# Two transformer layers on one core: fills, layer norms and half of the NaN guards on other engines, products of zeros in TensorE's waits, and a new order of the steps

## The chip, the core and the metric

The kernel runs on one core of one Trainium2 chip. A core has five engines that run at the same time and meet at semaphores: TensorE (PE in the rows; its weight loads are PEld), VectorE (DVE), ScalarE (ACT), GpSimd (POOL) and SyncE (SP), and 16 DMA engines that move data between the chip's memory and the core's. The metric is the device time of one execution, in microseconds. The kernel before takes 377.43 us, the median of two runs (376.54 and 378.33). Times inside an execution come from one profiled execution of that kernel.

## The reference

Input x has 2 batch rows of 512 tokens with 128 features; the context has 77 tokens per batch row. All of it is fp32.

```
x += cross_attention0(layernorm(x), ctx)        # 16 heads of 8; 512 queries, 77 keys; output projection
x += experts0(layernorm(x))                     # router, top 2 of 8, square(relu(h @ w1)) @ w2, hidden 256
d  = layernorm(x)                               # n2
q, k, v = d @ Wq.T + bq, ctx @ Wk.T + bk, ctx @ Wv.T + bv
qk = where(isnan(q.k), -inf, q.k);  a = softmax(qk);  a = where(isnan(a), 0, a)
x += layernorm(a @ where(isnan(v), 0, v) + d) * gamma + beta
s  = layernorm(x)                               # n4
q, k, v = rope(s @ Wq), rope(s @ Wk_c @ Wk), s @ Wv_c @ Wv     # self-attention, 512 x 512, 16 heads
y  = rmsnorm(s + softmax(q.k / sqrt(8)) @ v @ Wo)
x += rmsnorm(y + swiglu(y @ Win) @ Wout + sum over top 2 of 4 experts of the chosen group)
```

## The kernel before, in words

Everything stays in the core's memory between the first loads and the two stores. X holds tokens on partitions (four tiles of 128 x 128 per batch row), XT the same with features on partitions.

**Steps and their order.** The program is one list of named steps, `ORDER`, written out by hand (line 52). Each engine's part walks down that list and issues what the step asks of it (`for step in schedule`), behind semaphore waits. So the place of a step in the list is its place in every engine's queue, DMA issues of SP (`FILL`, stacks) and of ACT (`LOAD`) included. The steps, with layer, batch row b and head group or tile behind the name:

- `STAT`, `NORM`: mean and variance on VectorE (n0 before layer 0's attention, n1 before its experts, n2, n3 and n4 around layer 1, r1 and r2 at the end). Of a layer norm (kinds that begin with n) VectorE computes the negated mean and variance + eps (lines 935, 936), GpSimd the power -0.5 and the product of both, `shift` (L471, called at 475 and 478), and ScalarE writes XN as scale x X + shift, four instructions (L791). `XT` transposes XN on TensorE (L567), ScalarE copies it out (L783).
- `QS`, `CKV`, `KP`: query and key projections (L553). For layer 2 they are rotated, on VectorE, with the sum and the split there too; a switch `SUM_ON_POOL`, False, would put this on GpSimd (line 505). Each result is split into three bf16 parts (high, middle, low), and SP stacks these on partitions by six DMAs (L426) into qT, kT or kTc, so that one 64-deep bf16 product gives a score at fp32 precision. Two of eight slots of each stack are filled beforehand with zeros or ones (`FILL`, L411), one of them takes the row of maxima.
- `SMAX`: scores of a head pair, of which VectorE takes the maximum (L1031 for the 77-key layers 0 and 1, L1027 for layer 2). `MCH` and `MTR` split the maxima, transpose them and stack them as a row of the queries, so that a second product gives scores less maximum.
- `ST`: that second product, with keys on partitions (77 x 1024 or 128 x 1024), and the exponential on ScalarE (L837). In layer 1 a guard follows: maximum with 0 over the same 77 x 1024, on GpSimd (L503), for all sixteen. `PV`: the product with the values, whose last column of ones gives the sum; `OC`, `OTR`: the group is copied, transposed and divided (L1077 and on). `OP`: output projection.
- `RT`, `RTE`: router. `FH`: hidden layer of one expert (four products of 512 columns), relu on ScalarE (L873) and the square, on ScalarE for odd experts (the set `ACT_SQUARES`) and on VectorE for even ones (L918). `FY`: output of two experts, accumulated on VectorE (L1189). `KVW`, `VP`, `Z1`, `FIN1`, `ZQ`: products of key and value weights, values of layer 2, the residual steps around layer 1, and zeroing of a slot.
- `GT`, `GTE`, `GH`, `SO`, `RO`, `OUT`: gates, hidden layers, shared and routed experts of the last network, and the store.

**Buffers of products.** PSUM holds three buffers `pairs_ps` of 2 x 512, one `misc_ps` and one `out_ps`. Small steps go to misc_ps, unless `BORROWING` lists them: then they take a turn of pairs_ps.

**Start.** GpSimd sets `zeros` and `ones` (lines 524 to 527; `ones` is multiplied by a column of the constants that is 1 on three partitions in eight, "three"), then blanks of the values and of the maxima (lines 528 to 538) and, after `NORM n0 1`, of V. TensorE's first instruction waits for the constants.

**Sizes of the transfers.** x 2 x 256 KB, constants 72.5, first weights (wa) 336, rows 128 and 384, f0 (router and first expert weights) 1028, f0y (second ones) 1024, wb (layer 1 and 2 weights) 640, trig 512, f1 1669; a fill 2 x 128 KB for queries or keys and 2 x 40 KB for the context; a stack six times 128 KB, for the context six times 40 KB.

## Time and profile before

| | us | share of the span |
|---|---|---|
| median of 2 runs | 377.43 | |
| the profiled execution, its own time | 378.17 | |
| its span | 376.40 | |
| TensorE busy | 287.2 | 76% |
| VectorE busy | 260.4 | 69% |
| ScalarE busy | 163.6 | 43% |
| GpSimd busy | 77.1 | 20% |

The span runs from the first to the last instruction; an execution's own time is 1.77 us longer. A row of the timeline gives start, duration, engine, line, operation, output <- inputs, partitions x elements and how often it stands in a run, and in brackets the idle time before it and what ended that. Rows of stages give the length of a stretch and each engine's busy time in it; PEclk is TensorE's granted clock as a share of the full 2.4 GHz (1.2 GHz is 0.50), a mean over the stretch.

Landmarks of the program in that execution: the first score product starts at 24.92, the first expert product (`FH 0 0`) at 62.33, batch row 0's expert products end at 91.48, those of batch row 1 end at 151.50; the second layer-1 score stage runs from 169.28, the first maximum of layer 2 is at 191.18, its last at 295.86, and TensorE's last product ends at 366.92.

### The profile page before, as it was taken

The page shows a single profiled execution, that of the slowest core. Times are in us where ns is not written, and L with a number is a line of the kernel's source. Part 1 is how long each engine was busy: PE and PEld are TensorE (multiplying, and loading weights), DVE is VectorE, ACT ScalarE, POOL GpSimd, SP SyncE. Part 2 cuts the span into 40 slices and gives each one's busy share as a digit, 9 for nine tenths or more (in the row PEclk, how much of TensorE's full clock was granted, in tenths as well). Part 3 has the DMA queues.
Part 4 walks back from the last instruction along what each step waited for, and adds up shares of the span by engine and source line. Part 5 has one row for each costly group of instructions (what it writes and reads, how often), then busy time and mean ns, then how long its engine had stood idle before and what let it go on. Part 6 is the DMA issues. An engine that isn't in the chain of part 4 may idle for free.

```text
span 376.4 us, 4711 instructions
## 1 busy us (share of the span) xinstructions
PE 287.2 (76%) x1678; PEld 130.3 (35%) x1678; DVE 260.4 (69%) x653; ACT 163.6 (43%) x210; POOL 77.1 (20%) x67
## 2 busy tenths in 40 slices
PE   1624988998659999328158986958799999999990
PEld 1212343767334837104011221412122233644640
DVE  4548434755474748856979879888999544488885
ACT  1500758543524474122024287423777998201200
POOL 6710001000210588320039904000000010010001
PEclk9999999999968999855855589895999999999997
DMA  6990001000231000030410013050000000000000
GB/s 206 256 265 24 1 23 42 3 0 1 72 82 41 3 0 2 0 85 2 126 55 0 9 26 157 11 160 7 2 7 2 7 2 0 1 2 0 28 1 28
DMA packets 13447, 16.33 MB, mean 43 GB/s; under 512 B 3568, under 2 KB 12016, under 8 KB 13040
## 3 DMA queue, kind: packets, MB, share of 16 engines
q1 hardware_dynamic: 12560, 10.65, 11.0%
q10 hardware_dynamic: 864, 5.38, 4.3%
q8 instruction: 13, 0.21, 0.2%
q14 instruction: 10, 0.08, 0.1%
HBM read 6.46 MB, written 0.52 MB: 19 GB/s over the span
## 4 chain that ended last, share of the span: by engine, by line
PE 47%; DVE 22%; ACT 10%; issue 9%; DMA 6%; POOL 3%; SPq 3%; POOLq 0%; DVEq 0%; ACTq 0%
PE pairs_ps L553 31%; DVE mx L1027 10%; PE out_ps L553 9%; ACT pT L837 4%; DMA qT<-qpl 4%; DVE mx L1031 3%; SPq L426 3%; PE misc_ps L567 2%; PE misc_ps L553 2%; DMA qT<-mpl 2%; ACT XN L791 2%; DVE turned L918 1%; ACT oT L857 1%; POOL rstd L471 1%; PE misc_ps L704 1%
## 5 line engine op out<-in xcount | busy, mean ns | idle before, releaser
L837 ACT ACTIVATE pT<-pairs_ps 128x1024 f32<-128x1024 f32 (+1 forms) x96 | 94.0, 1026 | 73.4 <-PE pairs_ps L553 73.0
L1027 DVE TENSOR_REDUCE mx<-pairs_ps 128x2 f32<-128x1024 f32 x64 | 74.3, 1216 | 3.6 <-PE pairs_ps L553 3.1
L471 POOL TENSOR_TENSOR rstd<-var,consts 128x4 f32<-128x4 f32 x14 | 14.2, 1018 | 236.8 <-DVE var L939 133.9
L553 PE MATMUL pairs_ps<-experts,hid 128*128 128x128 f32 (+1 forms) x352 | 61.9, 334 | 0.0
L503 POOL TENSOR_SCALAR pT<-pT 77x1024 f32<-77x1024 f32 x16 | 44.0, 2765 | 47.0 <-ACT pT L837 47.0
L553 PEld LDWEIGHTS pairs_ps<-experts,hid 128*128 128x128 f32 x352 | 44.9, 192 | 16.2 <-issue 16.2
L553 PE MATMUL pairs_ps<-XT,experts 128*128 128x512 f32 x96 | 45.6, 619 | 0.3 <-ACT XT L783 0.2
L553 PE MATMUL pairs_ps<-kT,qT 64*128 64x512 bf16 x128 | 28.8, 479 | 7.8 <-DVE rest L918 2.3
L553 PE MATMUL out_ps<-pT,V 128*32 128x512 f32 x256 | 34.1, 617 | 0.1
L1031 DVE TENSOR_REDUCE mx<-pairs_ps 128x8 f32<-128x616 f32 x32 | 23.4, 792 | 13.5 <-PE pairs_ps L553 13.5
L553 PE MATMUL pairs_ps<-qT,kT 64*128 64x512 bf16 x128 | 24.3, 405 | 6.3 <-DVE mx L1027 3.4
L553 PE MATMUL pairs_ps<-kTc,qT 64*128 64x77 bf16 x256 | 12.5, 256 | 20.1 <-DMA qT<-qpl 16.5
L553 PEld LDWEIGHTS pairs_ps<-XT,experts 128*128 128x128 f32 x96 | 18.0, 197 | 20.8 <-issue 20.8
L553 PE MATMUL out_ps<-pT,Vc 77*32 77x512 f32 x128 | 23.1, 766 | 1.5 <-ACT pT L837 1.2
L1189 DVE SCALAR_TENSOR_TENSOR X<-pairs_ps,gw,X 128x128 f32<-128x128 f32 x64 | 18.0, 344 | 9.0 <-PE pairs_ps L553 8.6
L873 ACT ACTIVATE relu<-pairs_ps 128x1024 f32<-128x1024 f32 x16 | 16.3, 1021 | 16.3 <-PE pairs_ps L553 16.3
L791 ACT ACTIVATE XN<-X,shift,rstd 128x128 f32<-128x128 f32 x32 | 13.2, 484 | 20.8 <-POOL shift L471 20.8
L918 DVE TENSOR_TENSOR hid<-relu 128x1024 f32<-128x1024 f32 x8 | 9.8, 1225 | 17.5 <-ACT relu L873 17.4
L1189 DVE SCALAR_TENSOR_TENSOR ACC<-pairs_ps,gw,ACC 128x128 f32<-128x128 f32 x64 | 19.5, 346 | 2.9 <-PE pairs_ps L553 2.0
L553 PEld LDWEIGHTS pairs_ps<-kTc,qT 64*128 64x128 bf16 x256 | 8.6, 128 | 31.1 <-DMA qT<-qpl 19.8
L553 PE MATMUL pairs_ps<-qT,kTc 64*77 64x512 bf16 x64 | 15.4, 517 | 3.8 <-DMA qT<-mpl 2.2
L553 PEld LDWEIGHTS pairs_ps<-kT,qT 64*128 64x128 bf16 x128 | 6.1, 100 | 31.9 <-DVE mx L1027 13.3
(168 smaller groups left out, 300.9 us busy)
## 6 DMA issues: line engine op xcount, KB each, us to landing
...
```

Of the source, the lines that this page charges most:

```text
L426: sp.dma_start(slot(to, s, width), planes[part][:, :]).then_inc(landed, 16)
L471: return pool.tensor_tensor(out, a, c, op)
L503: pool.tensor_scalar(heads, heads, 0.0, None, ALU.max).then_inc(done["GUARD"], 1)
L553: return nc.tensor.matmul(out, lhsT, rhs, start=start, stop=stop)
L567: last = nc.tensor.transpose(small_ps(step)[:, t * P:(t + 1) * P], source[kind][b][:, t, :], ident)
L791: ins = nc.scalar.activation(dst[b][:, t, :], src[b][:, t, :], ACT.Identity, bias=shift[b][:, t:t + 1], scale=rstd[b][:, t:t + 1])
L837: nc.scalar.activation(pT[n % PT_BUFS][0:rows_, 2 * (p % 2):2 * (p % 2) + 2, :], pair_ps(step)[0:rows_, :, :], ACT.Exp, scale=SCALE[layer] ...
L873: first = nc.scalar.activation(relu[n % 2][:, :], src, ACT.Relu).then_inc(pairs.read_sem(step), 1)
L918: return V_.tensor_tensor(out, a, c, op)
L1027: V_.tensor_reduce(mx[k][:, t, :, p % n], ps[:, :, :], AX.X, ALU.max).then_inc(pairs.read_sem(step), 1)
L1031: V_.tensor_reduce(dst, src, AX.X, ALU.max).then_inc(pairs.read_sem(step), 1)
L1189: return V_.scalar_tensor_tensor(out=acc[:, t, :], in0=src, scalar=w, in1=acc[:, t, :], op0=ALU.mult, op1=ALU.add)
```

## The change

- A new `ORDER` and a new `BORROWING`. Both batch rows' layer-0 attention and experts now stand together ahead of layer 1; the first fills and loads stand in another order (f0y and wb later, rows and trig first); layer 1's values and guards stand later.
- `ACT_SQUARES` holds all sixteen experts.
- Eight of the sixteen guards of layer 1 (odd head pairs) are on VectorE (`DVE_GUARDS`).
- Layer norms are written by VectorE, (X - mean) x rstd in one instruction per tile; `nmean` and `shift` are gone, and with them GpSimd's second step and ScalarE's four instructions.
- `ones` is built by memsets alone, without the constants; blanks of V stand at GpSimd's start, those of Vc and mcat at VectorE's.
- TensorE gets products of `zeros` and `ones` (bf16, 512 columns) that nobody reads: 8 at the start (`FIRST_PRODUCTS`), 93 ahead of 40 steps into misc_ps once its last content is read (`MISC_PLACES`), 101 ahead of 21 steps into the buffer that the step itself will overwrite (`OWN_PLACES`).

The diff, cut to its core:

```diff
 ORDER = """
-    LOAD f0, FILL c0, LOAD f0y, STAT n0 0, FILL q1, FILL q0, STAT n0 1, CKV 0, NORM n0 0, XT n0 0, NORM n0 1, QS 0 0,
-    XT n0 1, QS 0 1, SMAX 0 0 0 0, SMAX 0 0 1 0, SMAX 0 0 2 0, FILL k0, LOAD wb, SMAX 0 0 3 0, SMAX 0 0 4 0,
...
+    LOAD rows, LOAD f0, FILL q0, LOAD trig, STAT n0 0, FILL k1, NORM n0 0, FILL c0, STAT n0 1, CKV 0, NORM n0 1,
+    XT n0 0, QS 0 0, XT n0 1, QS 0 1, SMAX 0 0 0 0, SMAX 0 0 1 0, SMAX 0 0 2 0, LOAD f0y, SMAX 0 0 3 0, SMAX 0 0 4 0,
...
-ACT_SQUARES = {("FH", b, e) for b in range(B) for e in range(1, E, 2)}
+ACT_SQUARES = {("FH", b, e) for b in range(B) for e in range(E)}
...
+DVE_GUARDS = {("ST", 1, b, p, 0) for b in range(B) for p in range(1, HP, 2)}
+MISC_PLACES = """
+    SMAX 0 1 6 0 1, ST 0 0 3 0 1, ST 0 1 3 0 1, ST 1 0 3 0 6, PV 1 0 1 0 1, SMAX 1 1 6 0 3, SMAX 1 1 7 0 5,
...
+OWN_PLACES = """
+    CKV 0 18, QS 0 0 3, XT n0 1 2, SMAX 0 0 0 0 10, MTR 0 0 0 5, MTR 0 1 0 1, OTR 0 0 2 1, MTR 1 0 0 1, XT n2 1 3,
+    SMAX 1 1 0 0 14, XT n4 0 11, MTR 1 1 0 1, ST 1 1 0 0 5, SMAX 2 0 0 0 3, MTR 2 0 0 6, ST 2 0 0 0 8, XT n4 1 1,
+    MTR 2 0 1 1, ST 2 0 4 0 1, OP 2 1 3, GH 1 0 3
+FIRST_PRODUCTS = 8
...
# GpSimd
             def STAT(step, kind, b):
                 pool.wait_ge(*after("NORMSTATS", kind, b))
-                power = tt(rstd[b][:, :], var[b][:, :], minus_half, ALU.pow)
-                if kind[0] == "n":
-                    link(power)
-                    power = tt(shift[b][:, :], nmean[b][:, :], rstd[b][:, :], ALU.mult)
-                power.then_inc(done["RSTD"], 1)
+                tt(rstd[b][:, :], var[b][:, :], minus_half, ALU.pow).then_inc(done["RSTD"], 1)
...
-            link(pool.memset(ones[:, :], 1.0))
-            pool.wait_ge(loaded["consts"], 16)
-            pool.tensor_scalar(ones[:, :], ones[:, :], col["three"], None, ALU.mult).then_inc(planes_set, 1)
+            link(pool.memset(ones[:, :].bitcast(U32), 0))
+            link(pool.memset(ones[0:3 * DH, :], 1.0))
+            pool.memset(ones[64:64 + 3 * DH, :], 1.0).then_inc(planes_set, 1)
...
# TensorE
+            def products(to, n):
+                for _ in range(n):
+                    mm(to, zeros[:, 0:P], ones[:, :])
+
+            def keep_awake(step):
+                if step in MISC_PRODUCTS:
+                    before = [s for s in small_steps if schedule.index(s) < schedule.index(step)]
+                    if before:
+                        pe.wait_ge(*misc.read(before[-1]))
+                    products(misc_ps[:, :], MISC_PRODUCTS[step])
+                if step in OWN_PRODUCTS:
+                    unit = psum_uses(step)[0]
+                    wait_free(pairs if unit == "pairs" else misc, step)
+                    products(pair_ps(step)[:, 0, :] if unit == "pairs" else misc_ps[:, :], OWN_PRODUCTS[step])
...
# ScalarE
-            def NORM(step, kind, b):
...
-                    ins = nc.scalar.activation(dst[b][:, t, :], src[b][:, t, :], ACT.Identity,
-                                               bias=shift[b][:, t:t + 1], scale=rstd[b][:, t:t + 1])
...
# VectorE
+                if kind[0] == "n":
+                    for t in range(T):
+                        ins = V_.tensor_scalar(dst[b][:, t, :], src[b][:, t, :], mv[b][:, t, 0:1], rstd[b][:, t:t + 1],
+                                               ALU.subtract, ALU.mult)
+                    ins.then_inc(done["NORM"], 1)
+                    return
...
+            def ST(step, layer, b, p, kt):
+                if step not in DVE_GUARDS:
+                    return
+                n = prob_turn[layer, b, p // 2, kt]
+                dve.wait_ge(*pairs.read(step))
+                heads = pT[n % PT_BUFS][0:C, 2 * (p % 2):2 * (p % 2) + 2, :]
+                V_.tensor_scalar(heads, heads, 0.0, None, ALU.max).then_inc(done["GUARDD"], 1)
```

The change moves instructions on every engine. At TensorE's start, up to the first scores of layer 0, there stands before (`wa` are the first weights with the context, `L567` a transposition; columns are line, operation, output <- inputs, size):

```order
L553 MATMUL pairs_ps<-wa 128x160
L553 MATMUL pairs_ps<-wa 77x128 x2
L567 MATMUL misc_ps<-consts,XN 128x128 x4
L553 MATMUL pairs_ps<-XT,wa 128x512
L567 MATMUL misc_ps<-consts,XN 128x128 x4
L553 MATMUL pairs_ps<-XT,wa 128x512
L553 MATMUL pairs_ps<-kTc,qT 128x77 x64
```

and now:

```order
L557 MATMUL misc_ps<-ones,zeros 128x512 x26
L557 MATMUL misc_ps<-wa 128x160
L557 MATMUL misc_ps<-wa 77x128 x2
L588 MATMUL pairs_ps<-consts,XN 128x128 x4
L557 MATMUL pairs_ps<-ones,zeros 128x512 x3
L557 MATMUL pairs_ps<-XT,wa 128x512
L557 MATMUL misc_ps<-ones,zeros 128x512 x2
L588 MATMUL misc_ps<-consts,XN 128x128 x4
L557 MATMUL misc_ps<-XT,wa 128x512
L557 MATMUL pairs_ps<-ones,zeros 128x512 x10
L557 MATMUL pairs_ps<-kTc,qT 128x77 x72
```

Nothing of the old sequence changed places; 41 products of zeros came in between, 26 of them ahead of all.

TensorE after the second experts of batch row 0, before (`experts` with `hid` is the experts' output, `pT,Vc` a value product and `qT,kTc` scores of layer 0's second batch row, `consts,oT` transposed attention output):

```order
L553 MATMUL pairs_ps<-XT,experts 128x512 x6
L553 MATMUL pairs_ps<-experts,hid 128x128 x32
L553 MATMUL out_ps<-pT,Vc 32x512 x4
L553 MATMUL pairs_ps<-qT,kTc 77x512 x4
L553 MATMUL out_ps<-pT,Vc 32x512 x4
L704 MATMUL misc_ps<-consts,oT 128x128 x8
L704 MATMUL pairs_ps<-consts,oT 128x128 x4
L567 MATMUL misc_ps<-consts,XN 128x128 x4
L567 MATMUL pairs_ps<-consts,Z 128x128 x4
L553 MATMUL misc_ps<-XT,wb 128x512
```

and now, in the same place:

```order
L557 MATMUL pairs_ps<-experts,hid 128x128 x16
L588 MATMUL pairs_ps<-consts,XN 128x128 x4
L557 MATMUL pairs_ps<-experts,hid 128x128 x16
L557 MATMUL pairs_ps<-XT,experts 128x512 x6
L557 MATMUL misc_ps<-experts,XT 128x8 x4
L557 MATMUL pairs_ps<-XT,experts 128x512 x2
L588 MATMUL pairs_ps<-consts,XN 128x128 x4
L557 MATMUL pairs_ps<-experts,hid 128x128 x16
L557 MATMUL misc_ps<-XT,wb 128x512
L557 MATMUL pairs_ps<-XT,experts 128x512 x2
L557 MATMUL pairs_ps<-experts,hid 128x128 x16
```

Batch row 1's experts now follow batch row 0's at once, with the transpositions (`consts,XN`) and the query projection of layer 1 (`XT,wb`) between them; the attention of layer 0 that stood here is done ahead.

VectorE at the end of batch row 1's experts, where layer 1's norm and the first output groups of its attention lie. Before (`X<-pairs_ps,gw,X` accumulates the experts' output, `oR` is an output group of attention):

```order
L1189 SCALAR_TENSOR_TENSOR X<-pairs_ps,gw,X 128x128 x8
L928 BN_STATS bn<-X 128x6 x4
L931 BN_AGGR mv<-bn 128x2 x4
L935 TENSOR_SCALAR nmean<-mv 128x4
L936 TENSOR_SCALAR var<-mv 128x4
L1068 STREAM_TRANSPOSE oR<-out_ps 128x512
L1077 TENSOR_SCALAR rinv<-oR 128x16
```

and now (`pT<-pT` is a guard):

```order
L1214 SCALAR_TENSOR_TENSOR X<-pairs_ps,gw,X 128x128 x16
L1086 TENSOR_SCALAR pT<-pT 77x1024
L942 BN_STATS bn<-X 128x6 x4
L945 BN_AGGR mv<-bn 128x2 x4
L949 TENSOR_SCALAR var<-mv 128x4
L1086 TENSOR_SCALAR pT<-pT 77x1024
L1093 STREAM_TRANSPOSE oR<-out_ps 128x512
L1102 TENSOR_SCALAR rinv<-oR 128x16
L1103 RECIPROCAL rinv<-rinv 128x16
L932 TENSOR_TENSOR Z<-oR,rinv 128x128
L1086 TENSOR_SCALAR pT<-pT 77x1024
L960 TENSOR_SCALAR XN<-X,mv,rstd 128x128 x4
```

Three guards and an output group now stand between the last accumulation and the norm's four instructions (L960), which are on this engine.

## Rows read from the trace of the kernel before

**Rows 1.** Stages, whole kernel: stretch, length, busy us (instructions) per engine, PEclk, DMA share, GB/s

```profile
0.00:24.92 24.92, 7.79 (x18) 3.92 (x19) 10.78 (x32) 7.41 (x14) 14.15 (x27) 1.00 0.89 243
24.92:62.33 37.41, 28.47 (x257) 13.02 (x257) 21.27 (x56) 18.49 (x27) 1.23 (x2) 1.00 0.17 41
62.33:91.48 29.15, 29.15 (x172) 21.38 (x176) 15.09 (x47) 14.09 (x15) 0.00 (x0) 1.00 0.02 4
91.48:151.50 60.02, 50.35 (x331) 30.28 (x330) 37.66 (x110) 28.64 (x37) 25.51 (x13) 0.91 0.11 32
151.50:169.28 17.78, 4.50 (x16) 1.52 (x16) 12.84 (x48) 4.46 (x10) 4.90 (x7) 0.66 0.17 45
169.28:191.18 21.90, 10.67 (x84) 5.42 (x86) 15.39 (x28) 2.23 (x5) 0.35 (x2) 0.66 0.28 74
191.18:295.86 104.68, 85.91 (x490) 22.82 (x486) 96.15 (x138) 58.41 (x69) 26.91 (x14) 0.80 0.11 35
295.86:366.92 71.06, 70.40 (x324) 31.90 (x320) 45.76 (x175) 29.91 (x36) 3.03 (x3) 1.00 0.02 5
366.92:376.40 9.48, 0.00 (x0) 0.00 (x0) 5.46 (x21) 0.00 (x0) 1.01 (x1) 0.78 0.07 28
```

**Rows 2.** Groups by line and shape: busy us, mean ns, idle before, releaser

```profile
L1027 DVE TENSOR_REDUCE mx<-pairs_ps 128x2 f32<-128x1024 f32 x64 | 74.3, 1216 | 3.6 <-PE pairs_ps L553 3.1
...
L503 POOL TENSOR_SCALAR pT<-pT 77x1024 f32<-77x1024 f32 x16 | 44.0, 2765 | 47.0 <-ACT pT L837 47.0
...
L837 ACT ACTIVATE pT<-pairs_ps 77x1024 f32<-77x1024 f32 x32 | 31.5, 1017 | 57.1 <-PE pairs_ps L553 57.1
...
L1031 DVE TENSOR_REDUCE mx<-pairs_ps 128x8 f32<-128x616 f32 x32 | 23.4, 792 | 13.5 <-PE pairs_ps L553 13.5
...
L791 ACT ACTIVATE XN<-X,shift,rstd 128x128 f32<-128x128 f32 x32 | 13.2, 484 | 20.8 <-POOL shift L471 20.8
...
L918 DVE TENSOR_TENSOR hid<-relu 128x1024 f32<-128x1024 f32 x8 | 9.8, 1225 | 17.5 <-ACT relu L873 17.4
```

**Rows 3.** Timeline, start: projection of queries, their stacks, first score product

```profile
12.92 2.05 PE L553 MATMUL pairs_ps<-XT,wa 128*128 128x512 f32 x2 [0.77 <-ACT XT L783]
...
15.71 7.85 SPq L426 DMA_DIRECT2D qT<-qpl  x12
...
24.92 0.96 PE L553 MATMUL pairs_ps<-kTc,qT 64*128 64x77 bf16 x24 [6.29 <-DMA qT<-qpl]
```

**Rows 4.** Timeline, TensorE: like work in different stretches

```profile
98.93 0.66 PE L567 MATMUL misc_ps<-consts,XN 128*128 128x128 f32 x4 [0.44 <-ACT XN L791]
...
100.35 1.10 PE L553 MATMUL misc_ps<-XT,wb 128*128 128x512 f32 x2 [0.33 <-ACT XT L783]
...
158.80 1.12 PE L567 MATMUL misc_ps<-consts,XN 128*128 128x128 f32 x4 [5.96 <-ACT XN L791]
...
174.19 3.74 PE L553 MATMUL pairs_ps<-XT,wkv 128*128 128x512 f32 x4 [0.30 <-ACT XT L783]
...
209.50 1.07 PE L553 MATMUL pairs_ps<-qT,kTc 64*77 64x512 bf16 x4
...
241.95 1.96 PE L553 MATMUL pairs_ps<-XT,wkv 128*128 128x512 f32 x4
```

**Rows 5.** Timeline, GpSimd and VectorE side by side, and VectorE alone

```profile
148.97 2.76 POOL L503 TENSOR_SCALAR pT<-pT 77x1024 f32<-77x1024 f32 x1 [1.56 <-ACT pT L837]
...
149.53 0.51 DVE L1077 TENSOR_SCALAR rinv<-oR 128x16 f32<-128x16 f32 x1
...
158.89 1.27 POOL L471 TENSOR_TENSOR X<-X,rows 128x512 f32<-128x512 f32 x1 [1.82 <-ACT XN L791]
...
159.09 1.09 DVE L935 TENSOR_SCALAR nmean<-mv 128x4 f32<-128x4 f32 x1
...
180.02 0.43 DVE L998 CAST kpl<-turned 128x512 bf16<-128x512 f32 x1
...
212.54 0.15 DVE L1077 TENSOR_SCALAR rinv<-oR 128x16 f32<-128x16 f32 x1
```

More of the change, by code:

```diff
@@ L120 @@
 BORROW = set(steps_of(BORROWING))
+MISC_PRODUCTS = {entry[:-1]: entry[-1] for entry in steps_of(MISC_PLACES)}
+OWN_PRODUCTS = {entry[:-1]: entry[-1] for entry in steps_of(OWN_PLACES)}
 def psum_uses(step):
@@ L291, in build @@
         rstd = pair("rstd", [P, T])
-        nmean = pair("nmean", [P, T])
-        shift = pair("shift", [P, T])
         gl = pair("gl", [P, T, GW])
@@ L335, in after @@
             if kind == "GUARD":
-                same = [s for s in schedule if s[0] == "ST" and s[1] == 1]
-                return done[kind], same.index(("ST",) + args) + 1
+                step = ("ST",) + args
+                same = [s for s in schedule if s[0] == "ST" and s[1] == 1 and (s in DVE_GUARDS) == (step in DVE_GUARDS)]
+                return done["GUARDD" if step in DVE_GUARDS else "GUARDP"], same.index(step) + 1
             return done[kind], nth[(base.get(kind, kind),) + args]
@@ L497, in ST @@
             def ST(step, layer, b, p, kt):
-                if layer != 1:
+                if layer != 1 or step in DVE_GUARDS:
                     return
@@ L524, in _ @@
             pool.memset(zeros[:, :].bitcast(U32), 0)
[L525 to L537 removed]
+            link(pool.memset(ones[:, :].bitcast(U32), 0))
+            link(pool.memset(ones[0:3 * DH, :], 1.0))
+            pool.memset(ones[64:64 + 3 * DH, :], 1.0).then_inc(planes_set, 1)
+            pool.wait_ge(planes_set, 1)
+            for b in range(B):
+                pool.memset(V[b][:, :, :, DH + 1:VW], 0.0)
+                last = pool.memset(V[b][:, :, :, DH:DH + 1], 1.0)
             last.then_inc(zeroed, 1)
@@ L541, in _ @@
                     parts[step[0]](step, *step[1:])
-                if step == ("NORM", "n0", 1):
-                    for b in range(B):
-                        last = pool.memset(V[b][:, :, :, :], 0.0)
-                    link(last)
-                    for b in range(B):
-                        last = pool.memset(V[b][:, :, :, DH:DH + 1], 1.0)
-                    last.then_inc(zeroed, 1)
         @block.tensor
@@ L765, in _ @@
                      "FH": FH, "FY": FY, "GH": GH, "SO": SO, "RO": RO}
+            pe.wait_ge(planes_set, 1)
+            products(misc_ps[:, :], FIRST_PRODUCTS)
             pe.wait_ge(loaded["consts"], 16)
@@ L769, in _ @@
                 if step[0] in parts:
+                    keep_awake(step)
                     parts[step[0]](step, *step[1:])
@@ L783, in XTstep @@
                 nc.scalar.copy(XT[b][:, :], small_ps(step)).then_inc(misc.read_sem(step), 1)
-            def NORM(step, kind, b):
-                if kind[0] != "n":
-                    return
-                src, dst = NORMS[kind]
-                act.wait_ge(*after("RSTD", kind, b))
-                for t in range(T):
-                    ins = nc.scalar.activation(dst[b][:, t, :], src[b][:, t, :], ACT.Identity,
-                                               bias=shift[b][:, t:t + 1], scale=rstd[b][:, t:t + 1])
-                ins.then_inc(done["NORM"], 1)
             def cast_parts(step):
@@ L1244, in _ @@
             parts = {"STAT": STAT, "NORM": NORM, "CKV": CKV, "QS": QS, "KP": KP, "SMAX": SMAX, "MCH": MCH, "MTR": MTR,
-                     "OC": OC, "OTR": OTR, "OP": OP, "Z1": Z1, "FIN1": FIN1,
+                     "ST": ST, "OC": OC, "OTR": OTR, "OP": OP, "Z1": Z1, "FIN1": FIN1,
                      "RT": RT, "RTE": RTE, "GT": GT, "GTE": GTE, "FH": FH, "FY": FY, "GH": GH, "SO": SO, "RO": RO,
                      "OUT": OUT}
+            for layer in range(2):
+                for b in range(B):
+                    V_.memset(Vc[layer][b][0:C, :, DH + 1:VW], 0.0)
+                    V_.memset(Vc[layer][b][0:C, :, DH:DH + 1], 1.0)
+            for i in range(2):
+                last = V_.memset(mcat[i][:, :].bitcast(U32), 0)
+            last.then_inc(blanked, 1)
             dve.wait_ge(loaded["consts"], 16)
@@ L1284 @@
                          ctxT.reshape(P, B * CP)], axis=1)
[L1285 to L1286 removed]
+    cols = np.stack([a["L0_xattn_bq"][at], a["L0_xattn_bk"][at], a["L1_xattn_bq"][at], a["L1_xattn_bk"][at]], axis=1)
     consts = np.concatenate([np.eye(P, dtype=f32), np.tile(np.arange(E, 0, -1, dtype=f32), (P, 1)),
```

132 lines of the change are left out of this document (63 added, 69 removed).

## The prediction, written before the changed kernel ran

> **What bounds the kernel now.** I read the stages first: busy time and granted clock of each engine between landmarks of the program [rows 1]. The reader is to see that no engine bounds all of it. From 62.33 to 91.48 TensorE is busy for all 29.15 us (the expert products of one batch row). From 191.18 to 295.86 VectorE is busy for 96.15 of 104.68 us: the maxima of layer 2. From 295.86 TensorE is busy for 70.40 of 71.06 us, and the last 9.48 us are a chain of small steps. In between, 151.50 to 191.18, no engine is full: TensorE works 15 of 39.7 us, at a granted clock of 0.66, between the levels of 1.2 and 2.4 GHz. Then the groups of instructions [rows 2] for the prices, and the timeline [rows 3 to 5] for the start, for the two levels of the clock and for what VectorE does while GpSimd runs.
>
> The clock's price: the same four products took 3.74 us at 174 and 1.96 us at 242; the two halves of a 512-column projection took 2.05 us at 13 and 1.10 us at 100 [rows 3, 4]. The first stage prints 1.00, but its 2.05 us says that TensorE ran at the low level there. So both levels occur, 1.2 and 2.4 GHz, and what the clock costs is read from such pairs.
>
> **The change, part by part.**
> *Squares.* Eight leave VectorE, 8 x 1.225 = 9.8 us [rows 2], for ScalarE, whose 14.09 us in the expert stage lie beside 29.15 of TensorE [rows 1]. Neither bounds that stage, so no gain by itself; if TensorE's cover went, ScalarE's two operations per product (some 2.1 us) would still be shorter than TensorE's share of 29.15/8 = 3.6.
>
> *Norms.* Ten of them, forty ScalarE instructions, go to VectorE, and GpSimd's second step goes. On the path that replaces 4 x 0.484 = 1.94 us [rows 2]. VectorE shows no such instruction over 128 x 128: four of them are 512 elements a lane, so not below one 512-element cast, 0.43 us [rows 5], and I bound them above by ScalarE's 1.94. I take 0.9, nearer the cast because VectorE does it. Each norm saves the path 1 us and costs VectorE 0.9; five lie where VectorE is to be the bound (4.5 us).
>
> *Guards.* Eight of sixteen leave GpSimd (2.765 us each [rows 2]). On VectorE 1024 elements lie between two casts' 512 at 0.43, less one start (0.7), and the 1.225 of a two-input operation over 1024 [rows 2, 5]; I take 0.9, so 7 us, nearly all in VectorE's part. A GpSimd guard no longer sits four deep ahead of a value product.
>
> *Sum and split of rotated queries and keys.* The switch for GpSimd is False in both kernels; seven VectorE operations per step stay. Zero.
>
> *Start.* The fills no longer wait for the constants, so SyncE starts them 2 us sooner, but two more (keys of batch row 1) now stand ahead of the context's six stacks and the queries' six. Twenty-six products of zeros stand ahead of the first projection. A 512-column bf16 product alone has no row: four took 1.07 us at the low level where two run side by side [rows 4], so each costs 0.27 to, by the fp32 one, 3.74/4 = 0.94; I take 0.43 low and 0.22 high. From 2.5 us on, nine low and seventeen high end near 10 us, 4 us later than the first projection starts now by the trace; the queries follow at the high level and faster norms bring them back, and the sixth query stack, the last of batch row 0, is issued at about 15.71 + 6 x 7.85/12 = 19.6, as now [rows 3]. It is then DMA that decides: 243 GB/s for 24.92 us, 6.1 MB [rows 1]. By the sizes in the code 4.6 MB now stand up to that stack, plus 1.7 MB (f0y, wb) that ScalarE will issue at an estimated 17 us: 4.6/0.243 = 19 us to 6.3/0.243 = 26 us. I take 26.5, since the queues have less to do before 17.
>
> *To the first expert product.* 37.41 us now [rows 1]. Two more exponentials come first (2 x 1.017, [rows 2]); TensorE's 28.47 us of work there fall if it is at the high level, by at most half of its first 10 us. 37.4 + 2 - 4.5 = 35.
>
> *Expert stage.* Both batch rows' products now stand together: 2 x 29.15 = 58.3; five transpositions of 0.66 = 3.3; two projections of 1.10 = 2.2 [rows 1, 4]. The eight maxima of layer 1 (8 x 0.792 = 6.3 [rows 2]) lie half beside the last two products: 2.8. Small steps 1.1 and a wait for the query stack 1.3 are estimates, no row shows them in that place. 69, where the trace has 29.15 + 60.02 = 89.2. The layer-1 scores and values that used to fill TensorE's waits there come afterwards.
>
> *Scores and norms of layer 1.* 17.78 + 21.90 = 39.7 now [rows 1]. The first piece loses 1 us of norm and 1.4 us of low clock (0.46 and 0.95, [rows 3, 4]: 1.12 against 0.66, 2.05 against 1.10), but the norm now stands on VectorE behind guards and an output group: 18.6. The second becomes VectorE's: 15.39 us busy now, plus two norms 1.8, three guards 2.7, and by estimate 4.3 for statistics and sums that stood earlier, 3.3 for two output groups, 1.6 for stacking: 29.1. Guards on GpSimd hold some VectorE operations: 0.36 us each in the one case shown, 0.51 against 0.15 elsewhere [rows 5]; eight guards and their like, 1.5. With that 18.6 + 29.1 + 1.5 = 49.2.
>
> *Layer 2.* VectorE's 96.15 us lose the two output groups (3.3) and gain a guard and two norms (2.7): 95.5. Its waits were 8.5; with TensorE at the high level I leave 6. 101.5. The 83 products in it, 18 us high, lie in TensorE's waits.
>
> *Tail.* TensorE's 71.06 + 9.48 = 80.54 keep their work. Two steps now follow their transposition with only products between (an estimated 0.75 each), and ScalarE changes between exponentials and other functions more often, which I take as 0.5: 82.5.
>
> **Sum.** 26.5 + 35 + 69 + 49.2 + 101.5 + 82.5 = 363.7 against a span of 376.40. The execution's own time is 1.77 us above its span: 365.5, against 378.17. It lies 0.2% above the median of the runs shown, 377.43: **365 us**.
>
> **A rule against the change.** VectorE ran a small scale at 159.09 for 1.09 us, until GpSimd's 1.27 us addition ended; but at 149.53 another ended after 0.51 us while GpSimd's guard ran on to 151.73 [rows 5]. The Trainium skill, SBUF — State Buffer (section "SBUF: two separate sides") says that the port pair shared by the two engines is an exclusive lock, held for the whole instruction by whichever starts first, and that VectorE's operations in a two-port mode, or with two inputs while GpSimd reads, wait for it. The first pair agrees, the guard does not. By that rule the 1.5 us above would be some 11.
>
> **The rivals.**
> *VectorE is held (rival 1).* A guard holds VectorE to its end: eight guards, half of 2.765 each, 11 us instead of 1.5, all where VectorE is the bound; or the start lands at 30 us and layer 2 keeps its 8.5 us of waits, 6 more together. 365 + 9.5 = 374.5. For it: the 1.09 us. Against: the 0.51 us, 2.2 us ahead of the guard's end.
> *TensorE stays at the low level (rival 2; slower).* Products of zeros may not raise the granted clock. Then the 83 in layer 2 cost 0.43 each, 36 us on top of 85.91 [rows 1]: 122 against VectorE's 101.5. It decides as soon as TensorE's sum there passes 101.5. 365 + 20 + 3 elsewhere = 388. Against it: within the stretches at 0.66 to 0.80 the same group of four ran at either level, 3.74 and 1.96 [rows 4], so the level does rise again once TensorE works, and 85.91 was partly low already.
> *More is won (rival 3).* The start is not held by DMA (22), TensorE is at the high level from the start (33), guards cost 0.7 and VectorE waits 3 us in layer 2 (98): 22 + 33 + 68 + 47 + 98 + 81 = 349, 351 in the median's terms. For it: 24 us of idle TensorE between 151 and 191. Against it: VectorE's own work, which only moves.
> *It does not do what it says.* True of the sum on VectorE, priced at nothing.
>
> **How the numbers follow.** Forecast 0.50, spread 358 to 373 (prices of guards and norms from end to end move it by 6 either way, the start by 4). Rival 1 0.26, rival 2 0.09, rival 3 0.15. The measurement tells about 2%, 7.5 us: faster means below 369.9. Faster: 0.85 of the forecast, rival 3, a little of rival 1: 0.60. Within: 0.30. Slower: rival 2 and the end of rival 1: 0.10. Below 354 lies half of rival 3, above 377 rival 2 and little else: the range is 354 to 377.
>
> **What would show it.** Right: the first score product near 26, the first expert product near 61, expert products without a break for some 69 us, the first layer-2 maximum near 180 and the last near 281, the clock near 1.00 from 150 on, and a guard on VectorE below 1 us. Wrong: VectorE scales or casts that last to the end of a GpSimd guard; a clock of 0.7 or less in layer 2 with products of 0.43; a first score product after 29; a tail above 86.

## The result

The changed kernel takes 365.25 us (median of 11 runs, 363.09 to 367.12) against 378.51 for the kernel before: a ratio of 0.9654, 95% interval 0.9622 to 0.9686. The forecast was 365, the range 354 to 377. A ratio, here and below, leaves out executions more than 1.5% longer than the fastest of the same kernel; a median does not. The profiled execution took 367.19, its span 365.30; the span of the median execution is 363.5, so the stages below add up to 1.8 us more than the median has.

The stages of the changed kernel, between the same landmarks as in [rows 1], with the expert stage cut at 95.90 and the one behind it at 153.07 (stretch, length, busy us and instructions of PE, PEld, DVE, ACT, POOL, granted clock, DMA share, GB/s):

```profile
0.00:26.51 26.51, 14.97 (x58) 6.62 (x60) 13.68 (x48) 4.22 (x6) 9.22 (x16) 0.95 0.88 253
26.51:64.25 37.74, 33.12 (x286) 14.56 (x289) 21.35 (x56) 20.41 (x26) 1.02 (x1) 0.72 0.15 30
64.25:95.90 31.65, 31.65 (x196) 23.95 (x193) 15.72 (x67) 18.17 (x20) 1.01 (x1) 1.00 0.07 18
95.90:133.50 37.60, 35.31 (x248) 24.09 (x249) 24.52 (x80) 18.59 (x20) 4.83 (x3) 0.95 0.12 32
133.50:153.07 19.57, 13.94 (x78) 4.48 (x80) 18.66 (x49) 8.36 (x10) 12.25 (x6) 1.00 0.16 41
153.07:184.78 31.71, 24.38 (x152) 8.79 (x157) 28.00 (x64) 7.40 (x8) 14.41 (x6) 0.83 0.20 54
184.78:282.58 97.80, 87.58 (x530) 25.17 (x534) 95.30 (x137) 49.08 (x54) 4.58 (x4) 0.99 0.12 36
282.58:355.85 73.27, 72.06 (x329) 32.16 (x328) 45.49 (x174) 32.78 (x38) 3.02 (x3) 1.00 0.02 5
355.85:365.30 9.45, 0.00 (x1) 0.00 (x0) 5.45 (x21) 0.00 (x0) 1.01 (x1) 0.62 0.07 28
```

| stage | before | forecast | measured |
|---|---|---|---|
| to the first score product | 24.92 | 26.5 | 26.51 |
| to the first expert product | 37.41 | 35 | 37.74 |
| expert products of both batch rows | 89.2 | 69 | 69.25 |
| to the first maximum of layer 2 | 39.7 | 49.2 | 51.28 |
| maxima of layer 2 | 104.68 | 101.5 | 97.80 |
| tail | 80.54 | 82.5 | 82.72 |
| span | 376.40 | 363.7 | 365.30 |

TensorE's granted clock in layer 2 is 0.99 where it was 0.80, and VectorE waits 97.80 - 95.30 = 2.5 us there instead of 8.5. The groups that answer to [rows 2] (line, engine, operation, shapes, count, busy us, mean ns, idle before): guards on either engine, and the norm on VectorE:

```profile
L520 POOL TENSOR_SCALAR pT<-pT 77x1024 f32<-77x1024 f32 x8 | 24.9, 3129 | 37.8 <-ACT pT L851 37.8
...
L960 DVE TENSOR_SCALAR XN<-X,mv,rstd 128x128 f32<-128x128 f32 x32 | 9.5, 358 | 4.1 <-POOL rstd L492 4.0
...
L1086 DVE TENSOR_SCALAR pT<-pT 77x1024 f32<-77x1024 f32 x8 | 6.5, 808 | 0.1
```

VectorE's guard, estimated at 0.9, costs 0.81. The norm, estimated at 0.9 for its four instructions, occupies 1.11 on the timeline where VectorE runs alone. GpSimd's guard became longer, 3.13 where it was 2.77.

### The profile page after: what moved, and what is told of

The parts are those of the page before. It is cut to its first block, busy times and chain, and to the rows that moved or that the text cites. A ratio compares the mean times of both kernels' runs of the same rounds, so it can differ in the third digit from the quotient of the medians.

```text
span 365.3 us, 5081 instructions
## 1 busy us (share of the span) xinstructions
PE 313.0 (86%) x1862; PEld 139.8 (38%) x1880; DVE 268.2 (73%) x693; ACT 159.0 (44%) x180; POOL 51.4 (14%) x40
## 4 chain that ended last, share of the span: by engine, by line
PE 41%; DVE 28%; issue 17%; DMA 5%; POOL 4%; ACT 3%; SPq 1%; POOLq 0%; DVEq 0%; ACTq 0%
PE pairs_ps L557 27%; DVE mx L1044 7%; PE out_ps L557 6%; DVE mx L1048 5%; PE misc_ps L557 4%; DMA qT<-qpl 3%; POOL pT L520 3%; DMA qT<-mpl 2%; DVE ACC L1214 2%; ACT pT L851 2%; DVE turned L932 1%; DVE XN L960 1%; POOL rstd L492 1%; DVE rest L932 1%; DVE ACC L932 1%
## 5 line engine op out<-in xcount | busy, mean ns | idle before, releaser
L557 PE MATMUL misc_ps<-ones,zeros 128*128 128x512 bf16 x129 | 39.9, 423 | 4.1 <-POOL ones L544 2.5
L557 PE MATMUL out_ps<-pT,V 128*32 128x512 f32 x256 | 33.3, 603 | 0.0
L520 POOL TENSOR_SCALAR pT<-pT 77x1024 f32<-77x1024 f32 x8 | 24.9, 3129 | 37.8 <-ACT pT L851 37.8
L557 PE MATMUL pairs_ps<-qT,kT 64*128 64x512 bf16 x128 | 23.1, 384 | 5.1 <-DVE mx L1044 3.3
L557 PE MATMUL pairs_ps<-kT,qT 64*128 64x512 bf16 x128 | 23.8, 398 | 3.3 <-DVE mx L1044 2.4
L557 PE MATMUL pairs_ps<-kTc,qT 64*128 64x77 bf16 x256 | 11.7, 242 | 15.4 <-DMA qT<-qpl 9.8
L557 PE MATMUL out_ps<-pT,Vc 77*32 77x512 f32 x128 | 19.4, 683 | 4.3 <-DVE oR L1093 2.2
L557 PEld LDWEIGHTS misc_ps<-ones,zeros 128*128 128x128 bf16 x138 | 11.9, 103 | 26.7 <-issue 17.0
L807 ACT COPY XT<-misc_ps 128x512 f32<-128x512 f32 x8 | 4.7, 586 | 35.7 <-PE misc_ps L588 35.7
L892 ACT ACTIVATE hid<-relu 128x1024 f32<-128x1024 f32 x16 | 16.9, 1057 | 1.2
L557 PEld LDWEIGHTS pairs_ps<-kTc,qT 64*128 64x128 bf16 x256 | 7.8, 119 | 23.3 <-DMA qT<-qpl 11.5
```

The lines of the kernel that those rows point to most:

```text
L520: pool.tensor_scalar(heads, heads, 0.0, None, ALU.max).then_inc(done["GUARDP"], 1)
L557: return nc.tensor.matmul(out, lhsT, rhs, start=start, stop=stop)
L807: nc.scalar.copy(XT[b][:, :], small_ps(step)).then_inc(misc.read_sem(step), 1)
L892: nc.scalar.activation(h2[n % 4][:, :, :].rearrange("p c n -> p (c n)"), relu[n % 2][:, :], ACT.Square).then_inc(done["SQA"], 1)
```

## The experiments

All are timed against the kernel before on the same chip in three rounds. The stretches below are those of the table; "behind the experts" is the one from the last expert product to the first maximum of layer 2.

**No products of zeros.**

```diff
-MISC_PLACES = """ SMAX 0 1 6 0 1, ...     -OWN_PLACES = """ CKV 0 18, ...     -FIRST_PRODUCTS = 8
+MISC_PLACES = """"""                      +OWN_PLACES = """"""               +FIRST_PRODUCTS = 0
```

> The changed kernel without any product of zeros (all 235 of them); order, norms and guards stay. Theory 1: the products hold TensorE's clock at the high level through its waits. Without them the projections at the start take 2.05 us instead of 1.10, the stretch from 133.5 to 184.8 shows a clock below 0.75 and layer 2 (97.8 us) returns some of its 104.7: 368 to 373 us against 365.25. The first score product stays near 26.5, since the landing of the query stacks decides it. Theory 2: the products are only filling: 365 us within 1. Theory 3: those ahead of the max rows (1.9 + 0.5 + 0.5 us on the chain of waits of layer 0) cost more than they give: 363.

The lists hold 202 such products, not the 235 of the expectation. Measured: 370.84, ratio 0.9792 (0.9727 to 0.9858). Of its own stretches, behind the experts and layer 2 (columns as above):

```profile
129.76:186.40 56.64, 33.56 (x170) 9.61 (x170) 47.68 (x111) 15.85 (x18) 26.57 (x12) 0.58 0.17 44
```
```profile
186.40:288.43 102.03, 77.56 (x454) 21.71 (x455) 95.67 (x137) 49.10 (x54) 4.58 (x4) 0.81 0.11 35
```

The clock is 0.58 and 0.81, where the changed kernel has about 0.89 over the first and 0.99 in the second, and the stretches are 5.4 and 4.2 us longer. In layer 2 VectorE is busy as long as with the products (95.67 and 95.30 us); what differs is its waits, 6.4 instead of 2.5, above all for scores, without the products and with them:

```profile
DVE mx L1035 <- PE pairs_ps L548: 2.4, 6, 0.6
```
```profile
DVE mx L1044 <- PE pairs_ps L557: 0.7, 2, 0.4
```

Theory 1 holds for these two stretches. It missed at the start, where the timeline of TensorE (start, duration, idle before) shows the products in the way:

```profile
10.28 2.05 PE L548 MATMUL pairs_ps<-XT,wa 128*128 128x512 f32 x2 [0.77 <-ACT XT L798]
...
22.22 0.96 PE L548 MATMUL pairs_ps<-kTc,qT 64*128 64x77 bf16 x24 [5.13 <-DMA qT<-qpl]
...
31.45 0.45 PE L548 MATMUL pairs_ps<-kTc,qT 64*128 64x77 bf16 x8 [4.62 <-DMA qT<-zeros]
```

Without the 26 products the first projection starts at 10.28 instead of 12.21 and the first score product at 22.22 instead of 26.51. Then a fill of batch row 1 is waited for, 4.62 us. The first expert product comes at 60.13 (64.25).

**Loads held back.**

```diff
-    LOAD rows, LOAD f0, FILL q0, LOAD trig, STAT n0 0, FILL k1, NORM n0 0, FILL c0, ...
+    FILL q0, STAT n0 0, NORM n0 0, FILL c0, ...
-    QS 0 1, SMAX 0 0 0 0, ...
+    QS 0 1, LOAD wb, LOAD rows, LOAD f0, LOAD f0y, LOAD trig, SMAX 0 0 0 0, ...
+                if name == "wb":
+                    act.wait_ge(q_stacked[1], 96)
```

> The changed kernel with the loads of wb, rows, f0, f0y and trig held until the first query stacks of both batch rows have landed, and the key fill of batch row 1 moved to the place of the other key fill. Theory 1: the volume on the DMA engines decides the start. The sixth query stack, issued at 18.9, then lands in some 3 us as later stacks do (2.4 to 2.7), and the first score product stands at 21 to 22 instead of 26.5: 360 to 361 us. Theory 2: the issue and landing of six stacks take that long by themselves: 26.5 and 365 us. Theory 3: the late loads hold something later (first expert product after 64.25, or the stack of the max row slower than 4.0 us): 365 or more although the first score product is early.

Measured: 366.71, ratio 0.9674 (0.9624 to 0.9724). What TensorE waited for from the first score product to the first expert product (us, times, longest):

```profile
PE pairs_ps L557 <- DMA qT<-mpl: 6.3, 1, 6.3
PE pairs_ps L557 <- DVE mx L1050: 2.5, 7, 0.6
PE pairs_ps L557 <- DMA qT<-qpl: 2.1, 1, 2.1
PE pairs_ps L557 <- DMA qT<-zeros: 1.9, 1, 1.9
```

The first score product stood at 22.91, so that volume on the DMA engines counted as theory 1 says. But the loads, issued from 28.47 on, met the stack of the max row: batch row 0's took 8.18 us to land, where the same one of the changed kernel took 2.3 and batch row 1's 4.0. The first expert product came at 64.72. Theory 3: the volume only moved, and the time is not to be told from the changed kernel's.

**A longer bridge to the first score product.**

```diff
-    ... XT n0 1 2, SMAX 0 0 0 0 10, MTR 0 0 0 5, ...
+    ... XT n0 1 2, SMAX 0 0 0 0 45, MTR 0 0 0 5, ...
```

> The changed kernel with 45 instead of 10 products of zeros ahead of the first score product, so that TensorE works through the 7.7 us in which it waits for the query stacks. Theory 1: that idle time let the clock fall, and the low level until about 46 us is why the stretch from 26.5 to 64.25 took 37.7 us and not 35. With the bridge the eight-product groups of scores take 0.31 instead of 0.44 us, the first value group 1.0 instead of 1.86, and the stretch shrinks by 2 to 3 us: 362 to 363 us. Theory 2: that stretch is set by VectorE's maxima, the landing of the max rows and ScalarE's exponentials: the clock is high and the time stays at 365 within 1.

(The bridge is these products, which fill the wait for the query stacks.) Measured: 363.53, ratio 0.9606 (0.9553 to 0.9659), which by itself does not part it from the changed kernel. Its timeline, TensorE:

```profile
16.22 9.66 PE L557 MATMUL pairs_ps<-ones,zeros 128*128 128x512 bf16 x44
26.35 0.59 PE L557 MATMUL pairs_ps<-kTc,qT 64*128 64x77 bf16 x24 [0.47 <-DMA qT<-qpl]
...
40.43 1.06 PE L557 MATMUL out_ps<-pT,Vc 77*32 77x512 f32 x8
```

Against the changed kernel:

```profile
16.67 2.10 PE L557 MATMUL pairs_ps<-ones,zeros 128*128 128x512 bf16 x9
26.51 0.96 PE L557 MATMUL pairs_ps<-kTc,qT 64*128 64x77 bf16 x24 [7.74 <-DMA qT<-qpl]
...
41.51 1.93 PE L557 MATMUL out_ps<-pT,Vc 77*32 77x512 f32 x8
```

There TensorE waited for 7.74 us and ran the same 24 products in 0.96 us, and the first value group (products with the values, `out_ps`, at 41.51) took 1.93. With the bridge these are 0.59 and 1.06 and the stretch is 33.9 us. But the stretch also varies between kernels with the same code up to there: 37.7 in the changed kernel and 37.1 with the squares put back (below), where the first value group took 1.93; 34.7 and 34.8 with all guards on GpSimd or VectorE, where it took 1.07 and 1.10 although the short bridge stood there too. With the long bridge TensorE was at the low level as well in between: four products of zeros took 1.91 at 32.32. So the level of the clock about the value group goes with the length, as theory 1 says; that the bridge sets it is not shown.

**All guards on GpSimd; all on VectorE.**

```diff
-DVE_GUARDS = {("ST", 1, b, p, 0) for b in range(B) for p in range(1, HP, 2)}
+DVE_GUARDS = set()                                                    # all on GpSimd
+DVE_GUARDS = {("ST", 1, b, p, 0) for b in range(B) for p in range(HP)}   # all on VectorE
```

> The changed kernel with all sixteen guards on GpSimd. Theory 1: a value product waits for four guards of 2.77 us in GpSimd's queue, 11 us a group of heads instead of 6.3, and one norm's power (rstd) stands behind them: the stretch from 133.5 to 184.8 (51.3 us) grows by 5 to 10: 370 to 375 us. Theory 2: VectorE is the bound there, loses 8 x 0.81 = 6.5 us, and GpSimd's guards return to 2.77 from 3.13: 361 to 364 us. Either way the eight remaining guards of each batch row show whether GpSimd is slowed by VectorE's guards (3.13 now, 2.77 before).

> The changed kernel with all sixteen guards on VectorE. All on GpSimd it took 375.84 us and the stretch between the last experts and the first maximum of layer 2 62.8 us instead of 51.3. Theory 1: what counts is GpSimd's queue (value products and one norm's power behind guards of 3.13 us): the stretch shrinks again, to 45 to 48 us, since eight guards cost VectorE 8 x 0.69 = 5.5 us and its own operations beside GpSimd's guards, which are longer by 5 us in sum (1.67 against 1.11, 1.26 against 0.16, 1.04 against 0.29, ...), return to their times: 360 to 362 us. Theory 2: VectorE is now the bound of that stretch (46.7 of 51.3 us busy) and takes the 5.5 us in full: 368 to 371 us.

Measured: 375.84 on GpSimd, ratio 0.9938 (0.9912 to 0.9964); 363.51 on VectorE, 0.9591 (0.9550 to 0.9632), whose interval still touches the changed kernel's. Behind the experts, what TensorE and VectorE waited for with all on GpSimd:

```profile
PE out_ps L557 <- POOL pT L520: 7.7, 5, 2.9
```
```profile
DVE oR L1093 <- PE out_ps L557: 11.5, 5, 2.9
DVE turned L932 <- PE pairs_ps L557: 2.7, 1, 2.7
```

Output groups wait for value products, and these for guards, of which four or more stand one behind the other in GpSimd's queue: the stretch is 62.8 us, against 51.3 and, with all on VectorE, 49.6. With none on GpSimd, VectorE's timeline has, behind the last experts:

```profile
132.59 1.29 DVE L1086 TENSOR_SCALAR pT<-pT 77x1024 f32<-77x1024 f32 x2
...
139.17 1.10 DVE L960 TENSOR_SCALAR XN<-X,mv,rstd 128x128 f32<-128x128 f32 x4
```

The changed kernel has there, on GpSimd and then on VectorE:

```profile
135.90 3.54 POOL L520 TENSOR_SCALAR pT<-pT 77x1024 f32<-77x1024 f32 x1 [2.18 <-ACT pT L851]
139.41 1.44 POOL L492 TENSOR_TENSOR rstd<-var,consts 128x4 f32<-128x4 f32 x1
140.43 6.27 POOL L520 TENSOR_SCALAR pT<-pT 77x1024 f32<-77x1024 f32 x2
```
```profile
137.78 0.17 DVE L949 TENSOR_SCALAR var<-mv 128x4 f32<-128x4 f32 x1
...
140.88 1.67 DVE L960 TENSOR_SCALAR XN<-X,mv,rstd 128x128 f32<-128x128 f32 x4
...
143.21 1.26 DVE L1102 TENSOR_SCALAR rinv<-oR 128x16 f32<-128x16 f32 x1
...
147.05 1.04 DVE L932 TENSOR_TENSOR Z<-oR,rinv 128x128 f32<-128x128 f32 x1
```

The norm's power stands behind a guard in GpSimd's queue: the variance is there at 137.95, the power begins at 139.41. It cost nothing, though: VectorE had other work until 140.80, and its norm follows at 140.88 without a wait. VectorE's own work beside GpSimd's guards is longer: without its own guards it is busy 46.66 - 5.79 = 40.9 us in the changed kernel and 45.86 - 8.98 = 36.9 with all guards on VectorE, 4.0 less. Like instructions show where: the norms' took 0.41 us instead of 0.34 in the mean, `Z` 0.42 instead of 0.29, `rinv` 0.38 instead of 0.27, two casts and one difference of rotated queries and keys more than twice as long, while maxima, statistics and transpositions kept their times. So seven more guards cost VectorE 3.2 us there, and 4.0 come back. The stretch is 1.7 us shorter; the other 0.9 are VectorE's waits, for the last expert products (1.8 and 1.2) and for an output group (0.6 and none). Theory 1 had the mechanism in VectorE's longer operations, not in the power, and not the size (49.6, not 45 to 48).

**Norms on ScalarE again; half of the squares on VectorE again.**

```diff
-                        ins = V_.tensor_scalar(dst[b][:, t, :], src[b][:, t, :], mv[b][:, t, 0:1], rstd[b][:, t:t + 1],
-                                               ALU.subtract, ALU.mult)
+                    ins = nc.scalar.activation(dst[b][:, t, :], src[b][:, t, :], ACT.Identity,
+                                               bias=shift[b][:, t:t + 1], scale=rstd[b][:, t:t + 1])
...
-ACT_SQUARES = {("FH", b, e) for b in range(B) for e in range(E)}         # the second kernel
+ACT_SQUARES = {("FH", b, e) for b in range(B) for e in range(1, E, 2)}
```

> The changed kernel with the layer norms' second half as before: shift on GpSimd, four instructions of 0.48 us on ScalarE instead of four on VectorE (1.1 us for the four in most places). Theory 1: each norm on the chain of waits costs 1.94 + 0.3 - 1.1 = 1.1 us more, in four or five places, and one of the two shift steps stands behind guards in GpSimd's queue: 369 to 371 us. Theory 2: VectorE is the bound behind the experts and in layer 2, and loses 5 x 1.1 us there: 362 to 366 us.

> The changed kernel with the squares of the eight even experts back on VectorE (1.225 us each). Theory 1, the prediction's: neither engine bounds the expert stage, TensorE does, so it stays near 69 us and the time at 365 within 1.5. Theory 2: VectorE holds norms, maxima and accumulations of the new order in that stage (40 of 69 us busy), and a square of 9.8 us in sum in front of them is waited for: the stage takes 71 to 74 us, 368 to 370.

Measured: norms 372.64, ratio 0.9843 (0.9789 to 0.9897); squares 369.90, ratio 0.9770 (0.9726 to 0.9814). Both lose in the expert stage: 73.2 and 73.7 us instead of 69.25. What TensorE waited for there, with the norms on ScalarE and with the squares on VectorE:

```profile
PE pairs_ps L563 <- ACT relu L903: 3.6, 5, 2.1
```
```profile
PE pairs_ps L557 <- DVE mx L1048: 2.6, 3, 1.7
```

In the changed kernel these waits are 0.7 and 0.9 us, so they account for 2.9 of the 3.9 us and 1.7 of the 4.5 by which the stage is longer; the rest is spread over smaller ones. Both engines have work of other steps in their queues during the expert stage now (norms, output projections, maxima), and 13 us of norms or 9.8 us of squares in front of it are in part waited for. Theory 2 on the squares; the norms cost more than their theory 1 said, and in another stage.

**The order alone; the rest alone.** The kernel before with the new `ORDER` and `BORROWING`, and the changed kernel with the old ones and no products.

```diff
-ORDER = """ LOAD f0, FILL c0, LOAD f0y, ...          (before, then the new text)
+ORDER = """ LOAD rows, LOAD f0, FILL q0, LOAD trig, ...
```

> The kernel before with nothing but the new order of steps and the new list of borrowed buffers: guards on GpSimd, norms on ScalarE, half of the squares on VectorE, no products of zeros. Theory 1: the new order is good only with the rest. Expert products of both batch rows stand together (69 to 72 us where 89 stood), but layer 1's guards and idle TensorE follow: without products 5.6 us more than the changed kernel, with GpSimd's guards 10.6 more, together 381 us or more, no faster than before's 378. Theory 2: the order carries most of the gain: 368 to 372 us.

> The changed kernel with the old order of steps and the old list of borrowed buffers, and without products of zeros (their places belong to the new order): guards, norms, squares and start as changed. Theory 1: in the old order layer 1's guards are spread out and rarely waited for, the norms save about 1 us each in some five places: 372 to 375 us against before's 378. Theory 2: new guards on VectorE stand in front of layer-2 maxima, where it is the bound, and cost what the norms save: 376 to 380 us.

Measured: order alone 395.47, ratio 1.0423 (1.0377 to 1.0468): slower than before. The rest alone 391.47, ratio 1.0334 (1.0290 to 1.0378): slower too. With the order alone, the stretch behind the experts, and what VectorE waited for in it:

```profile
145.89:208.49 62.60, 38.59 (x171) 10.58 (x170) 43.18 (x95) 20.78 (x30) 40.25 (x21) 0.60 0.15 40
```
```profile
DVE oR L1069 <- PE out_ps L554: 11.7, 5, 5.5
```

The new order puts layer 1's guards together behind the experts, and there GpSimd's queue and a clock of 0.60 take more (62.6 us instead of 39.7) than the expert stage gave (79.3 instead of 89.2). The start is 5.1 us later than in the kernel before as well:

```profile
30.03 0.96 PE L554 MATMUL pairs_ps<-kTc,qT 64*128 64x77 bf16 x24 [8.35 <-DMA qT<-qpl]
```

Undoing one part at a time cost 5.6 (products), 10.6 (guards), 7.4 (norms) and 4.6 us (squares). Their sum on top of 365.25 is 393.5, near the 395.47 of a kernel that has none of them. That kernel also sets `ones` the old way, which was not tried alone, so the two need not agree as closely as they do. With the rest alone, the maxima of layer 2:

```profile
195.89:307.38 111.49, 87.01 (x490) 22.59 (x486) 102.20 (x148) 55.19 (x61) 15.63 (x8) 0.79 0.11 33
```

VectorE is busy for 102.20 us there, 6.05 more than in [rows 1]: in the old order guards and norms fall where VectorE is the bound, and it still waits 9.3 us, at a clock of 0.79. That is theory 2, and more than it said. The stretch makes 6.8 of the 11.5 us by which this execution's span is longer; another 3 lie in the expert products of both batch rows (92.2 instead of 89.2).

**Both gains together, and the start cut anew.** First all guards on VectorE with the long bridge:

> The changed kernel with both edits that measured 363.5 alone: all guards on VectorE and 45 products of zeros ahead of the first score product. Theory 1: the two act in different stretches (26 to 64 us, and 133 to 185) and add: 361 to 362.5 us, ratio to the kernel before 0.953 to 0.957. Theory 2: one of the two 363.5 is only the spread of the first 64 us (60.2 to 64.7 in profiles of the same code there): 363.5.

Measured: 361.67, ratio 0.9570 (0.9524 to 0.9617), with 34.6 us to the first expert product and 49.7 behind the experts. The interval overlaps with those of either edit alone, so their adding up is likely but not shown. Then guards on VectorE with another start:

```diff
-    LOAD rows, LOAD f0, FILL q0, LOAD trig, STAT n0 0, FILL k1, NORM n0 0, FILL c0, STAT n0 1, CKV 0, ...
+    LOAD f0, FILL q0, STAT n0 0, FILL c0, FILL q1, NORM n0 0, STAT n0 1, CKV 0, ...
-    ST 0 0 0 0, ST 0 0 1 0, ...  ST 0 1 0 0, OTR 0 0 1, ...  FILL k0,
+    ST 0 0 0 0, LOAD wb, LOAD rows, ST 0 0 1 0, ...  ST 0 1 0 0, LOAD f0y, LOAD trig, OTR 0 0 1, ...  FILL k0, FILL k1,
-    CKV 0 18, ...  SMAX 0 0 0 0 10,
+    CKV 0 4, ...  SMAX 0 0 0 0 24,
```

> The changed kernel with all guards on VectorE and the start cut anew: 12 instead of 26 products of zeros ahead of the first projection, 24 ahead of the first score product, queries' fills of both batch rows first, loads of wb and rows after the first exponential, f0y and trig after the first of batch row 1, the key fill beside the other. Theory 1: the first projection starts at 7 to 8 us, the sixth query stack lands at 19 to 21, no fill is waited for, and loads meet no stack: the first expert product at 56 to 58, 358 to 360 us. Theory 2: as with the late loads the volume only moves, and a max row's stack or an expert load is waited for instead: 362 to 365 us. Theory 3: with fewer products at the start the clock falls before the first scores and the stretch to the first expert product stays at 37: 362 us.

Measured: 359.58 (355.27 to 361.73), ratio 0.9416 (0.9355 to 0.9478), by the medians 359.58/378.21 = 0.951: faster than both kernels. Its TensorE at the start:

```profile
2.50 4.16 PE L557 MATMUL misc_ps<-ones,zeros 128*128 128x512 bf16 x12 [2.50 <-POOL ones L544]
6.50 0.87 PE L557 MATMUL misc_ps<-wa 128*128 128x160 f32 x6
...
20.21 0.59 PE L557 MATMUL pairs_ps<-kTc,qT 64*128 64x77 bf16 x24
21.42 0.31 PE L557 MATMUL pairs_ps<-kTc,qT 64*128 64x77 bf16 x8 [0.62 <-DVE mx L1048]
...
25.91 1.91 PE L557 MATMUL pairs_ps<-ones,zeros 128*128 128x512 bf16 x4 [0.55 <-DVE mx L1048]
```

The first score product starts at 20.21 right behind the bridge, with no wait for a stack, and the first expert product at 56.42, as theory 1 said. How much of it is due to fewer products, to later loads or to the fills was not tried one by one. At 25.91 the products of zeros run at the low level again (1.91 for four), after score products of 0.31 us with waits of 0.39 for the maxima between them. So the ten products between there and the experts were taken out:

```diff
-    ... SMAX 0 0 0 0 24, MTR 0 0 0 5, MTR 0 1 0 1, OTR 0 0 2 1, MTR 1 0 0 1, ...
+    ... SMAX 0 0 0 0 24, MTR 1 0 0 1, ...
-    SMAX 0 1 6 0 1, ST 0 0 3 0 1, ST 0 1 3 0 1, ST 1 0 3 0 6, ...
+    ST 1 0 3 0 6, ...
```

> The recut start with the guards on VectorE (359.58 us), and without the ten products of zeros that stand in layer 0's attention between the first score product and the first expert product: five ahead of batch row 0's max row (1.91 us on the chain of waits there), one ahead of batch row 1's, and four singles of 0.54 to 0.61. Theory 1: they stand on the chain and the clock falls there all the same, so that they cost 1.9 + 3 x 0.55, about 3.5 us: the stretch from 20.2 to 56.4 takes 33 us instead of 36.2, and the time is 356 to 357. Theory 2: they shorten the low stretch of the clock behind them (value group of 1.93, then 1.16 and 1.06): without them two more value groups and some score products run at the low level and the gain is gone: 359 to 360 us.

Measured: 358.81 (358.28 to 361.02), ratio 0.9508 (0.9438 to 0.9578), not to be told from the one above. The stretch to the first expert product is 36.1 us, as with them (36.2):

```profile
34.92 1.94 PE L557 MATMUL out_ps<-pT,Vc 77*32 77x512 f32 x8
...
39.18 1.83 PE L557 MATMUL out_ps<-pT,Vc 77*32 77x512 f32 x8
...
41.73 1.06 PE L557 MATMUL out_ps<-pT,Vc 77*32 77x512 f32 x8 [0.16 <-ACT oT L871]
```

Two value groups run at the low level, where with the products the second took 1.16. What they cost they give back: theory 2.

## Why the prediction was right, and where its steps missed

The number was right because the stages in which the change acts most were: the expert products without a break (69 forecast, 69.25), more time behind them (49.2, 51.28) and less in layer 2. The direction of every stage's change was right but that of the second. That the sum came so close is luck in part: the second stage and the one behind the experts took 2.7 and 2.1 us more than forecast, layer 2 took 3.7 less. The worth of the parts was not right, and the runs show how much of the result hangs on each.

- *Squares.* Priced at nothing, by the old expert stage, in which neither engine was the bound. In the new order VectorE has other steps' work there, and the eight squares cost 4.6 us when put back.
- *Norms.* "Each norm saves the path 1 us": put back, the ten cost 7.4 us. Of the 5.4 by which the profiled spans differ, 3.9 lie in the expert stage, where TensorE waits 3.6 us for ScalarE's relu instead of 0.7. The price of ScalarE's queue was left out.
- *Guards.* VectorE's price was right (0.81 for 0.9). What GpSimd's queue would cost with sixteen in the new place was not priced: 10.6 us. It is why the change needs them moved.
- *VectorE held beside GpSimd.* Taken as 1.5 us; the two kernels with and without guards on GpSimd show 4.0. The Trainium skill, SBUF — State Buffer (section "SBUF: two separate sides"), has the shared port pair locked for a whole instruction, and the prediction's estimate by that rule was some 11. The measurement stands between: a norm's four instructions took 1.67 instead of 1.10 beside a guard; `Z`, with two inputs, took 0.29 at 144.79, in the midst of GpSimd's guards from 140.43 to 146.70, as it does alone; and GpSimd's guards were drawn out as well, from 2.77 to 3.13 and at most 3.54.
- *Start.* 26.5 was right to 0.01 us, by luck, as its reason is only half right. It was said that DMA decides alone and that the products' delay is made up; without the products the first score product came at 22.22, without the loads at 22.91, with less of both at 20.21. Either delay covers part of the other.
- *To the first expert product.* 35, measured 37.74. The step that failed is "if it is at the high level": TensorE had waited 7.74 us for the stacks and ran at the low level afterwards, and what decides the level there stays open. Where it ran high at the first value group, the stretch took 33.9 to 34.8, also in two kernels with the same code up to there.
- *Behind the experts.* 49.2, measured 51.28. Its first piece was put at 18.6 us, 3.2 of which stand for the norm's new place and come from no row; the pieces measured 19.57 and 31.71. The clock was expected near 1.00 from 150 on and was 0.83 between 153.07 and 184.78.
- *Layer 2.* 101.5, measured 97.80. The waits left were sized at 6 and are 2.5. Without products of zeros the stretch is 102.03: so what the step missed is that the products do not just fit into the waits, they shorten them, and that goes with a clock of 0.99 instead of 0.81.
- *The rivals.* Rival 2, a low clock in spite of the products, is refuted by the 0.99; the products of zeros ran at 0.22 to 0.23 us (44 in 9.66) and at 0.48 low. Rival 1's hold is there, but not to a guard's end, and with 4.0 us instead of 11. Rival 3's layer 2 (98) came true, its start (22) did not. The sum on VectorE was there before, as said.
